# Attention with its engine loops written out: 27 pairs of heads as straight code with constants

## The edit

In attention each of the five engine loops becomes a Python loop that writes the 27 steps out. The step number is then a constant, and with it every semaphore count and every address. The order of the instructions on each engine and what they compute stay as they were.

```diff
         step(0, 0, stores=False)                      # SyncE
-        with sp.Fori(0, TRIPS) as trip:
-            for i in range(NB):
-                step(trip * NB + (1 + i), (1 + i) % NB)
+        for n in range(1, TRIPS * NB + 1):
+            step(n, n % NB)
...
         step(0, 0, adds=False)                        # GpSimd
-        with pool.Fori(0, TRIPS) as trip:
-            for i in range(NB):
-                step(trip * NB + (1 + i), (1 + i) % NB)
+        for n in range(1, TRIPS * NB + 1):
+            step(n, n % NB)
...
         step(0, 0)                                    # TensorE
-        with pe.Fori(0, TRIPS) as trip:
-            for i in range(NB):
-                step(trip * NB + (1 + i), (1 + i) % NB)
+        for n in range(1, TRIPS * NB + 1):
+            step(n, n % NB)
...
         step(0)                                       # ScalarE
-        with act.Fori(0, TRIPS) as trip:
-            for i in range(NB):
-                step(trip * NB + 1 + i)
+        for n in range(1, TRIPS * NB + 1):
+            step(n)
...
         step(0, 0, turns=False)                       # VectorE
-        with dve.Fori(0, TRIPS) as trip:
-            for i in range(NB):
-                step(trip * NB + (1 + i), (1 + i) % NB)
+        for n in range(1, TRIPS * NB + 1):
+            step(n, n % NB)
```

## The program it belongs to

```python
xn = _layernorm(x, axis=-1)
# attention: each of 4 x 8 = 32 pairs of heads has two causal softmaxes over 1024 keys
scores = jnp.einsum('bhqd,bhkd->bhqk', q, k) / math.sqrt(dh)
attn = jax.nn.softmax((scores + causal[None, None]).astype(jnp.float32), axis=-1).astype(scores.dtype)
attn = attn[:, :nh] - attn[:, nh:] * lmbda
out = jnp.einsum('bhqk,bhkd->bhqd', attn, v)
...
# feed forward: 16 experts, 4 for each token, and one shared expert
x = x + _L0_attn_ref(xn, ...) + _L0_ffn_ref(xn, ...)
```

## Baseline

| what | before |
|---|---|
| median of 3 runs | 1449.46 us |
| the profiled execution, its own time | 1449.2 us |
| the profiled execution, its span | 1447.5 us |
| instructions in the span | 26398 |
| TensorE matmul busy | 1275.1 us (88%) |
| VectorE busy | 879.1 us (61%) |
| ScalarE busy | 609.4 us (42%) |
| GpSimd busy | 532.4 us (37%) |
| TensorE busy in 496 to 578 us | 77.91 of 82.00 us |
| instruction transfers (two queues) | 106 packets, 1.18 MB |

### Profiler output for the unedited kernel

How to read it: one execution, slowest core, us unless ns; L and a number is a source line. 1 busy time by engine, 2 the same in 40 slices (tenths; PEclk the granted TensorE clock), 3 DMA queues, 4 the chain that set the end, 5 groups by cost and what they waited for, 6 DMA issues and landing times. The chain is left out here.

```text
span 1447.5 us, 26398 instructions
## 1 busy us (share of the span) xinstructions
PE 1275.1 (88%) x6756; PEld 813.0 (56%) x6756; DVE 879.1 (61%) x2312; ACT 609.4 (42%) x1061; POOL 532.4 (37%) x993
## 2 busy tenths in 40 slices
PE   5437999999999999999999999984799999999995
PEld 4424444444444454444444454442788888888884
DVE  7666665656656665656656566653554544378875
ACT  3213443343344343344334344334566555454441
POOL 0011534534534443534534444554000000077775
PEclk9857999999999999999999999986899999999997
DMA  7515344344344344344335345357444545347673
GB/s 226 192 43 139 88 118 102 87 119 100 88 102 117 84 109 114 84 113 110 84 95 128 81 102 120 89 175 237 146 157 153 176 161 166 124 139 239 202 246 102
DMA packets 155770, 190.28 MB, mean 131 GB/s; under 512 B 50192, under 2 KB 111120, under 8 KB 154640
## 3 DMA queue, kind: packets, MB, share of 16 engines
q1 hardware_dynamic: 142608, 153.44, 38.5%
q0 software_dynamic: 13056, 35.67, 7.6%
HBM read 73.43 MB, written 56.62 MB: 90 GB/s over the span
## 5 line engine op out<-in xcount | busy, mean ns | idle before, releaser
L939 ACT ACTIVATE probs<-ps_s 128x512 f32<-128x512 f32 (+7 forms) x512 | 306.2, 648 | 443.8 <-PE ps_s L841 441.9
L858 PE MATMUL ps_o<-probs,v_ones 128*64 128x512 f32 (+3 forms) x1536 | 343.1, 527 | 6.0 <-POOL probs L719 5.8
L989 DVE CUSTOM_DVE_ANT_0 masked_part<-ps_x,mask 128x384 bf16<-128x384 f32 (+2 forms) x442 | 219.1, 497 | 169.8 <-PE ps_x L817 160.9
L719 POOL TENSOR_SCALAR_AFFINE_SELECT probs<-probs 128x128 f32<-128x128 f32 x512 | 146.3, 291 | 437.6 <-ACT probs L939 431.3
L817 PE MATMUL ps_x<-stack 96*128 96x512 f32 (+1 forms) x632 | 244.1, 406 | 37.0 <-DMA stack<-qk_lo 20.7
L817 PEld LDWEIGHTS ps_x<-stack 96*128 96x128 f32 x632 | 117.5, 195 | 261.1 <-DVE part_max L989 135.9
L1208 POOL DMA_INDIRECT picked<-slot_results,rows x128 | 132.3, 1034 | 307.2 <-DMA slot_results<-ys 264.2
L841 PE MATMUL ps_s<-stack 97*128 97x512 f32 (+3 forms) x768 | 238.2, 374 | 4.9 <-issue 2.2
L841 PEld LDWEIGHTS ps_s<-stack 97*128 97x128 f32 x768 | 133.1, 194 | 57.2 <-issue 20.7
L992 DVE TENSOR_REDUCE part_max<-ps_x 128x1 f32<-128x512 f32 x190 | 131.1, 690 | 48.5 <-PE ps_x L817 48.5
L748 POOL DMA_INDIRECT slot_tokens<-token,token_rows x128 | 129.5, 1011 | 53.1 <-issue 52.8
(11 more groups left out here) (192 smaller groups left out, 2131.3 us busy)
## 6 DMA issues: line engine op xcount, KB each, us to landing
stack<-qk_hi SPq DMA_DIRECT2D x256, 128.0 KB
xs<-slot_tokens SPq DMA_DIRECT2D x72, 256.0 KB, 2.8
slot_results<-ys SPq DMA_DIRECT2D x72, 256.0 KB, 2.0
stack<-qk_lo SPq DMA_DIRECT2D x128, 128.0 KB
xT<-turned SPq DMA_DIRECT2D x8, 1024.0 KB, 5.3
tokens_turned<-xT SPq DMA_DIRECT2D x32, 256.0 KB, 2.8
xg<-tokens_turned SPq DMA_DIRECT2D x8, 1024.0 KB, 7.4
x_in<-in_L_attn_x SPq DMA_DIRECT2D x8, 512.0 KB, 5.3
```

Source lines behind the costliest of these rows:

```text
L719: pool.affine_select(out=probs[:, at, c * P:(c + 1) * P], in_=probs[:, at, c * P:(c + 1) * P], compare_op=ALU.is_ge, fill=0.0, base=0, pat ...
L858: last = nc.tensor.matmul(ps_o[h * 64:(h + 1) * 64, q0:q1], v_ones[:, p, c, :], probs[:, (2 * c + h) % NP, q0:q1], start=(c == 0), stop=(c ...
L939: nc.scalar.activation(probs[:, s % NP, c * P:S], ps_s[h][:, c * P:S], ACT.Exp, scale=SCALE).then_inc(exped, 1)
L989: nc.vector.tensor_tensor_reduce(masked_part[:, m % 4, 0:width], part, mask[:, GRP - width:GRP], 1.0, -3e38, ALU.add, ALU.max, out).then_i ...
```

## Measured

The edit saved 2.5% of the run time.

The kernel after takes 1416.47 us (median of 4, 1413.97 to 1417.14), the kernel before 1449.79 us in the runs beside it (median of 4). The ratio is 0.975, with a 95% interval from 0.9728 to 0.9772.

The account below looks back on a forecast made before the run. TensorE was taken to set the pace in attention, its idle time going straight into the end. Removing 8 jumps at 3.8 us gives 30 us; 1449.5 - 30 = 1419 us, between 1413 and 1425 us.

Parts of the forecast that it names:

- the excess of a trip over three steps: Attention loop: a trip takes 81.88 us, three steps inside 78.1 us; the 3.8 us difference lies at the jump, 8 times.
- the transfer named in the row: Transfer the profile names as TensorE's releaser at the jump; last of a series begun before the jump ended, so not the cause.
- VectorE's unexplained 2.3 us: At the jump back VectorE idles 2.31 us no other engine explains ("issue"), so the normalisation TensorE needs comes late.
- I take the jumps themselves as the cause: At the end of each attention trip: the jump back itself costs the time, 8 x 3.8 = 30 us.
- little more: Constants in place of registers bring little more: the written-out step behind the loop has the same 0.45 us gap.
- straight code arrives in time: Longer attention code costs nothing: the first trip already runs code never seen before at 26.03 us a step.
- The way to the other side: Rival: new code arrives too late with five engines reading; 19 x 3.8 = 72 us added, 1521 us; slower 0.03.
- The clock: Behind TensorE's idle time at the jump the granted clock falls to mean 0.72 for 6 us, about the rest of 3.8 us.

## Afterwards

### Why the prediction was right, and in what it was not

**The main cause.** In the kernel before, VectorE's loop body lay so that its start had to be fetched again at each of the 8 jumps back. VectorE stood idle for 2.3 us each time (18.6 us in 8 places), just ahead of the normalisation that TensorE waits for, TensorE stood idle for 2.8 us in place of 0.45 us, and its clock fell behind that. Shown by moving the unchanged loop by 64 instructions: the kernel took 1418.5 us against 1449.3 us, and the packets on the instruction queue of VectorE, ScalarE, GpSimd and SyncE fell from 69 to 30. With VectorE's jump put elsewhere in the step they were 29, and 71 when that loop was moved back to the old position. Writing the loops out gains nearly the same by having no jump; with VectorE alone written out the kernel took 1416.7 us, and with all engines but VectorE 1455.3 us beside 1453.0 us for the kernel before.

**Right: where the time goes and how much.** The prediction read the excess of a trip over three steps, 81.88 - 78.1 = 3.8 us, and took it 8 times, 30 us, 1419 us. The 27 steps became 33.7 us shorter, and the kernel took 1416.5 us. Of that, 31.2 us are the excess behind the first trip: from the start of step 4 to that of step 28 the trace before has 656.27 us, and 8 trips at the first trip's 78.13 us are 625.04 us. The first jump was dearer than the one that was read: the step behind it took 31.11 us, the steps behind the seven others 29.75 to 29.85 us.

**Right: VectorE, not the transfer named in the row.** The profile put TensorE's idle time down to a transfer into the stack. The prediction took VectorE's unexplained 2.3 us as its cause, since the normalisation behind it is what TensorE needs. With only VectorE written out, the idle time of TensorE fell to 0.45 us although SyncE issued the transfers from the same loop as before.

**The step that was too wide: "I take the jumps themselves as the cause."** The prediction took it that a jump costs time by itself. Four of the five jumps cost nothing that shows: with VectorE alone written out and the other four loops kept, the kernel took 1416.7 us, against 1416.5 us with none. And VectorE's jump is cheap too when its target is at hand: with the loop moved by 64 instructions VectorE had no unexplained idle time at any of the 8 jumps, and the steps behind the last seven took 26.02 to 26.04 us, no longer than the others. What cost was the fetch behind VectorE's jump. That the sum came out all the same is because straight code has neither the jump nor the fetch, so the sum did not depend on which of them it was. The evidence was in the trace before: 69 packets alone do not tell that 40 of them were repeats, but 5 of them start in each trip, while with the loop moved none starts between 216 and 876 us.

**Too small: what constants bring.** The prediction said "little more", gave ScalarE slack and put nothing into the sum. A step became 0.09 us shorter (26.04 to 25.95 us), 2.4 us over 27 steps. It lies ahead of ScalarE's first exponential of a step, which waited 0.83 us for the scores before and 0.74 us after; from there TensorE's later scores in the step come 0.09 us earlier. ScalarE's timeline in step 2, before and after:

```profile
183.25 3.67 ACT L939 ACTIVATE probs<-ps_s 128x1024 f32<-128x1024 f32 x4 [0.83 <-PE ps_s L841]
...
182.22 3.73 ACT L936 ACTIVATE probs<-ps_s 128x1024 f32<-128x1024 f32 x4 [0.74 <-PE ps_s L839]
```

With only TensorE still in its loop the step kept the short length (700.60 us for 27), and so it did away from the jumps with only VectorE still in its loop (about 25.95 us); with only VectorE written out it did not (702.93 us). So neither TensorE's registers nor VectorE's make it longer by themselves. That ScalarE's own registers are the whole of it was not tried by itself.

**Right: straight code arrives in time.** The way to the other side was that five engines reading new code all the time would stall, at 1521 us. The first trip, 26.03 us a step on code not seen before, spoke against it, and the 27 steps after are all 25.95 us, with 22 packets more on the queue that TensorE's code comes by (37 to 59) and no step that is longer for them.

**The clock.** Behind the idle time of 2.8 us the granted clock fell to a mean of 0.72 over 6 us. That was counted within the 3.8 us of the trip, which is why the sum held: idle time alone would have given (2.83 - 0.45) x 8 = 19 us.

### What to carry to other kernels

A loop on an engine was not dear here because it jumps, but because the start of its body had to be fetched again, and for one and the same body that hung on where it lay. Compare the packets on the instruction queues with the size of the code, see whether packets keep coming while the loop runs, and look for idle time without a releaser at the loop's first instruction on each engine. If there is some, write out the loop on that engine alone, or shift it (here by 64 instructions) and measure; putting the jump at a place where its engine waits anyway hid most of a fetch here (3.9 us were left of some 31). Read the excess from whole trips against straight steps, since idle time alone leaves out what the clock loses behind it.

### What the hardware showed that was not expected

- A fetch behind a jump kept VectorE idle for 2.3 us, with the jump at another place of the step and a fetch 3.0 us, and 5 instruction packets came for each jump. Where that jump needed no fetch, 29 packets of 8192 bytes carried 0.24 MB for a built list of 3714 instructions on VectorE, ScalarE, GpSimd and SyncE. That gives an estimate of 64 bytes an instruction and 128 instructions a packet. By it VectorE's body of 291 instructions is about 19 KB, and the 5 packets of a jump, some 41 KB, are more than the whole body.
- The same body of 291 instructions starts 393 instructions into VectorE's built list in the kernel before, and was fetched again; at 457 it was not. With the jump at another place of the step it was not at 454, and it was at 649, 256 further than in the kernel before. The Trainium skill (Runtime: NRT & Kernel Launch, Instruction fetch mechanics) states blocks of 16 KiB or 256 instructions, two of them held, and a fetch when a taken branch leaves that window. The runs agree with a period of 256 and a body that can fit into two blocks or lie across three, but as well with a period of 128: the packets here are half such a block, and an odd number of them came for each jump. No run tells the two apart.
- TensorE's body is longer (446 instructions in the built list), and its queue carried 37 packets whenever its loop was kept, with only one of them between 212 and 922 us of the kernel before: it was not fetched again at the jumps. The same page of the Trainium skill gives TensorE a larger instruction store than the others, 128 KiB against 32 KiB; no run here tries its limit.
- A jump with its target at hand cost nothing that shows: with VectorE's loop moved by 64 instructions the steps behind the last seven jumps took 26.02 to 26.04 us, the steps within those trips 25.99 to 26.04 us.
